# A Mamba-block kernel on one core: sixteen turns over the batches, in a loop or laid out in a row

**Trace summary.** The page is one execution under the profiler, slowest core; times in us unless marked ns, Lnnn a source line. Parts: engine busy times, 40 slices in busy tenths (PEclk is TensorE's granted clock), DMA queues, the critical chain, the costliest instruction groups (busy, mean ns, idle before and its releaser), DMA issues. The chain is left out here.

```text
span 4510.2 us, 51449 instructions
## 1 busy us (share of the span) xinstructions
PE 3849.7 (85%) x13824; PEld 1310.1 (29%) x13840; DVE 4007.9 (89%) x3073; ACT 2813.2 (62%) x3528; POOL 3428.0 (76%) x2086
## 2 busy tenths in 40 slices
PE   3788988889898898988989888898988989889886
PEld 2222323223232322323223232232323223232221
DVE  2589998998989899898998989989898998989997
ACT  3566666666666665666666666666666656666663
POOL 2587877877778777787777778777787877878775
PEclk8899998989889898998989989898998989989998
DMA  1657576675757657576665757757577575766764
GB/s 40 154 150 193 150 196 159 180 190 140 186 149 190 185 151 189 146 189 171 175 183 139 200 149 189 191 140 192 140 191 183 157 185 150 188 166 179 191 168 113
DMA packets 217782, 752.45 MB, mean 167 GB/s; under 512 B 27400, under 2 KB 28816, under 8 KB 213392
## 3 DMA queue, kind: packets, MB, share of 16 engines
q1 hardware_dynamic: 217488, 748.91, 63.9%
HBM read 639.75 MB, written 75.50 MB: 159 GB/s over the span
## 5 line engine op out<-in xcount | busy, mean ns | idle before, releaser
L592 POOL TENSOR_TENSOR state<-state,c_all 128x1024 f32<-128x1024 f32 x1024 | 2399.8, 2360 | 291.0 <-DVE state L953 266.1
L953 DVE TENSOR_TENSOR_SCAN state<-dtb,ub 128x1024 f32<-128x1024 f32 x1024 | 2340.4, 2286 | 54.9 <-DVE ub L944 7.8
L1182 PE MATMUL ub<-u,spr 64*128 64x512 f32 x4096 | 1270.1, 684 | 380.0 <-DVE state L953 356.4
L795 ACT ACTIVATE dtb<-dtb,a_neg 128x1024 f32<-128x1024 f32 x1024 | 1159.6, 1141 | 416.4 <-DMA dtb<-dt_scratch 359.6
L944 DVE TENSOR_TENSOR ub<-ub,b_all 128x1024 f32<-128x1024 f32 x1024 | 1243.9, 1215 | 160.0 <-PE ub L1182 115.8
L1182 PEld LDWEIGHTS ub<-u,spr 64*128 64x128 f32 x4096 | 352.1, 198 | 1200.8 <-DVE state L953 771.0
L1198 PE MATMUL yp<-state,gat 128*32 128x512 f32 x4096 | 588.5, 648 | 6.1 <-POOL state L592 6.1
L1047 PE MATMUL mb<-xs,wtap 128*128 128x512 f32 x512 | 274.2, 685 | 19.7 <-DMA xs<-xn 10.6
L643 ACT ACTIVATE e_x<-mb,ncb 128x512 f32<-128x512 f32 x128 | 88.0, 687 | 242.6 <-PE mb L1047 242.6
L511 POOL TENSOR_SCALAR e_x<-e_x 128x1024 f32<-128x1024 f32 x64 | 66.5, 1040 | 214.3 <-ACT e_x L643 213.0
L668 ACT ACTIVATE dt<-mb 128x512 f32<-128x512 f32 x128 | 75.8, 592 | 236.1 <-PE mb L1078 236.1
(11 more groups left out here) (143 smaller groups left out, 4827.1 us busy)
## 6 DMA issues: line engine op xcount, KB each, us to landing
dtb<-dt_scratch SPq DMA_DIRECT2D x1024, 512.0 KB, 4.8
xs<-xn SPq DMA_DIRECT2D x128, 256.0 KB, 5.1
b_all<-bc_scratch SPq DMA_DIRECT2D x64, 512.0 KB, 6.4
c_all<-bc_scratch SPq DMA_DIRECT2D x64, 512.0 KB, 7.7
xt<-in_x SPq DMA_DIRECT2D x16, 1024.0 KB, 6.5
x_scratch<-xt SPq DMA_DIRECT2D x16, 1024.0 KB, 6.7
dt_scratch<-dt SPq DMA_DIRECT2D x64, 256.0 KB, 3.5
dt_scratch<-dt SPq DMA_DIRECT2D x128, 128.0 KB, 3.7
```

Source lines behind the costliest of these rows:

```text
L592: pool.tensor_tensor(v, v, c_all[:, c % 2, :], ALU.mult).then_inc(gated, 1)
L795: act.activation(dtb[:, k, :], dtb[:, k, :], ACT.Exp, scale=a_neg[:, GROUP[g]:GROUP[g] + 1]).then_inc(decayed, 1)
L953: dve.tensor_tensor_scan(state[:, g % STATES, :], dtb[:, k, :], ub[:, g % 2, :], 0.0, ALU.mult, ALU.add).then_inc(scanned, 1)
L1182: last = pe.matmul(ub[:, g % 2, h * HALF:(h + 1) * HALF], spr[lo:lo + TURN, GROUP[g] % 8, :], u[lo:lo + TURN, c % 2, h * HALF:(h + 1) * HA ...
```

**Old kernel.**

| what | value |
| --- | --- |
| time, median of 3 runs | 4504.09 us |
| time of the profiled execution | 4512.19 us |
| its span | 4510.2 us |
| instructions in it | 51449 |
| VectorE (DVE) busy | 4007.9 us, 89% |
| TensorE (PE) busy | 3849.7 us, 85% |
| GpSimd (POOL) busy | 3428.0 us, 76% |
| ScalarE (ACT) busy | 2813.2 us, 62% |
| scan L953, 1024 times | 2340.4 us, 2286 ns each |
| multiply L944, 1024 times | 1243.9 us, 1215 ns each |
| instruction queues q8 and q14 | 2.26 MB and 1.28 MB moved |
| mean granted TensorE clock | 0.912 |

**Reference program.**

```python
x = x + codebook(_gn(x))      # nearest of 256 words per pixel, kept by a threshold
x = x + mamba_block(_gn(x))   # below; L = 1024 pixels, 4 chunks of 64 channels

xn = layer_norm(xf, norm_g, norm_b)
chunks = xn.reshape(B, L, 4, D_MODEL)...          # D_MODEL = 64
xz = einsum('bld,ed->ble', x, in_proj_w)          # xi, z: 128 channels each
xc = silu(causal_conv(xi) + conv_b)
dt, Bs, Cs = split(einsum('bld,ed->ble', xc, x_proj_w))
dt = softplus(dt @ dt_proj_w.T + dt_proj_b)
def step(h, inp):                                 # 128 channels x 16 states
    dA = exp(dt_t[:, :, None] * A)
    h = dA * h + (dt_t * x_t)[:, :, None] * B_t[:, None, :]
    y = einsum('bds,bs->bd', h, C_t)
y = (y + xc * D_param) * silu(z)
out = layer_norm(y @ out_proj_w.T + skip * chunks) @ proj_w.T + proj_b
```

**Modification.** On each of the five engines (the SyncE program that issues the transfers, GpSimd, ScalarE, VectorE, TensorE) the hardware loop over batches 1 to 14 becomes a loop of the program's generator. Its body is written out 14 times, with b a number, so the values of the waits and the source and target of the transfers are constants. The instructions that do the work, their order on each engine and their semaphores are those of before.

```diff
@@ sync
             turn(FIRST, 0)
-            with sp.Fori(1, NB - 1) as b:
+            for b in range(1, NB - 1):
                 turn(LOOP, b)
             turn(LAST, NB - 1)
@@ gpsimd
-            with pool.Fori(1, NB - 1) as b:
+            for b in range(1, NB - 1):
@@ scalar
-            with act.Fori(1, NB - 1) as b:
+            for b in range(1, NB - 1):
@@ vector
-            with dve.Fori(1, NB - 1) as b:
+            for b in range(1, NB - 1):
@@ tensor
-            with pe.Fori(1, NB - 1) as b:
+            for b in range(1, NB - 1):
```

**Outcome.** Faster: a run takes 1.7% less time than it did.

| | us |
| --- | --- |
| before, median of 4 runs | 4506.83 (4501.54 to 4519.06) |
| after, median of 4 runs | 4432.93 (4424.98 to 4433.96) |
| ratio | 0.9828, 95% interval 0.9805 to 0.9852 |

The laid-out kernel is 1.7% faster, 74 us. When the same kernel was measured again later, it had a ratio of 0.9861 (0.9845 to 0.9877), 4437.2 against 4501.8 us, so the gain is 65 to 74 us.

What follows compares the result with a forecast made beforehand. VectorE, busy 89% of the span, was taken to bound the turns. From 4504 us, 35 us for the jump's stops and a guessed 6 us were subtracted, giving 4463 us, range 4440 to 4483 us.

Steps and rivals of the forecast that it cites:

- The stops at the loop's jump: At the 13 jumps back between turns, VectorE's 2.7 us stops lie on the path and go: 35 us less.
- the way to the other side: Long straight code runs out of fetched instructions, 2.7 us at four places of 14 turns: 4620 us; slower by over 0.5%: 0.03.
- the second term of the sum: Units after a jump at about 3.53 us, and part of VectorE's 101.1 us wait for TensorE's spread: some 6 us, a guess.
- the register arithmetic: Ahead of every wait; looks hidden, 3.45 us from scan to scan in loop and LAST alike; nothing counted in steady units.
- the jump's aftermath: After a jump the next units run at about 3.53 us for a while; counted within the guessed 6 us.
- the body was fetched anew in each pass: Instruction queues moved 3.54 MB, about 69 bytes per executed instruction, so the loop's body seems refetched already and the traffic stays.
- VectorE has no slack there: At the jump between turns, VectorE's stop, 2.75 us at batch 8, lies on the path.

Runs made afterwards that it cites:

- run 14: Not a follow-up run: part of "the same body run 14 times", the loop's body executed once for each of batches 1 to 14.

**Why the prediction was right in direction and too small.**

**The mechanism was right.** The stops at the loop's jump were forecast to be 2.7 us each on VectorE, 13 of them, all on the path, and to go. They went: the units around the jump took 243.7 us before and 207.8 us after, summed over 14 turns, 35.9 us. They were the wait for the code at the loop's head: with a branch hint and everything else as before, the kernel took 4454.0 instead of 4504.6 us, the time from VectorE's branch to its next instruction went from between 4.3 and 5.0 us to 0.24 us, and the instruction queues moved 0.56 instead of 3.54 MB. Longer straight code, the way to the other side, cost nothing: the laid-out kernel has 0.3 us of unexplained stops before VectorE's multiply between 500 and 4150 us.

**The step that failed** is the second term of the sum, "some 6 us more" for all that is not the stop itself, with nothing counted for the register arithmetic. It measured 43 us by the spans of the two profiled runs (78.5 - 35.9), and 29 to 38 us by the medians of two sets of runs (65 to 74, less 36). It has three parts.

1. The register arithmetic was taken to be hidden, on the evidence of two scans 3.45 us apart in the middle of a turn. In the first seven units of each turn it is not: one register operation stands between VectorE's multiply and its scan, and they run at 3.53 us. The forecast had seen this pace and put it down to the jump's aftermath. It is 7 x 14 x 0.083 = 8 us at most, and it is there in a loop without a stop as well.
2. Registers on TensorE were not thought of. With the loop and its registers on TensorE alone, no stop left in it, the kernel took 4452.2 us, 15 to 20 us above the laid-out one, and just as much with the plain loop, 4454.6 us. How 32 ns operations on a sequencer come to cost this was not taken apart. Units 52 to 55 are slower in every kernel that has them (217 to 225 us against 210 to 215 us), and time at half clock in the middle turns went up from 435 to 500 us with them, so part of it may be the next point.
3. The rest goes with TensorE's granted clock. A stop of VectorE stops the whole relay, TensorE has less to do, its clock falls or stays down longer, and its tiles come late in units behind. That a stop does this is shown where nothing else disturbs: with 7.8 us of added work in the middle of 13 turns the clock fell right there in each of the 13, and never at that place without it, and the eight units behind grew by 22 us. At the seams the clock was down for 13.7 us each time before the change and for 3.4 to 10.2 us after it.

   How much the clock costs beside the stops at the seams is told by the kernel with the branch hint, which keeps all registers. Its time at half clock in the middle turns is 507 instead of 650 us, and these turns took 61.5 us less, 36 us for the stops and 26 us elsewhere; 20 us of that stand in units 12 to 15. There the clock fell for 10.2 us or more in 11 to 13 of the 14 turns in each of the six kernels that have 13 stops on VectorE or TensorE and nothing to fill them, and in 3 to 9 turns in each of the twelve others; these units took 337 to 343 us in the six and 313 to 333 us in the twelve, one profile each. How a stop at the seam brings on a fall 12 units later is not shown. In one and the same laid-out kernel units 12 to 15 took 24.8 us in the turns with such a fall and 21.7 us in those without; over units 8 to 15 it is 2.4 us, and over the whole turn 0.8 and 2.3 us in two profiles. With a 2.3 us scan added at the seam, no branch and no register, the kernel took 4472.3 us, 6 to 11 us more than the scans themselves, and six idle matmuls a turn around the seam brought it back to 4461.8 us, with 8 such falls instead of 11. The same six matmuls made the laid-out kernel 15 us faster, 4422.1 against 4437.2 us.

The main cause of the 74 us is therefore the jump on VectorE: with the plain loop on VectorE alone the kernel took 4500.8 us, with a hinted loop there 4432.9 us. About 36 us of it are the stops as the trace shows them. For the rest of what the jump costs, 15 to 26 us in the comparison that keeps the registers, what the stops do to TensorE's clock is the cause that the runs speak for; they do not price it apart. The parts do not add up: VectorE's plain loop alone costs 64 to 68 us and TensorE's registers alone 15 to 20 us, together more than the 65 to 74 us of the whole change. That a turn which has the fall already can't have it a second time may be the reason; no run tests it.

**The rest of the reasoning.** That the body was fetched anew in each pass held for the kernel before: laid out, where all code has to be fetched once, the queues moved 2.84 MB for 44302 instructions, 64 bytes each, against 69 before. That "VectorE has no slack there" held for the stop, and should have led to the question of what the engines behind it do meanwhile.

**What stays open.** Why the clock falls in units 12 to 15 in some turns and not in others. In the kernel before and in both profiles of the laid-out kernel, every turn with the fall had units 8 to 11 wholly at full clock, and all but one of those without it had 1.9 to 2.4 us at half clock there; in the other kernels this holds for most turns and not for all. Sixteen idle matmuls in the first ten units of each turn made most of these falls shorter (3.4 us), at the price of 33 us in all. The fall was not made to happen or stay away by itself.

**What to carry to other kernels.**

A stop of the bounding engine is worth more than its own length when another engine's clock depends on being kept busy: here 36 us of stops were worth 50 to 68 us, and most of what came on top stood 12 and more units behind the stop. Where equal turns differ by the clock alone, their difference over the whole turn is the price to put on such a fall; the units in which it happens show more (3.1 us against 0.8 to 2.3 us here). Where a long loop must stay, a hint on its closing branch gives most of what laying it out gives (51 of 65 to 74 us), and of several waits ahead of an instruction, the one on the engine's own last result should be written first.

**What the runs showed of the hardware.**

- A loop's closing branch took 4.3 to 5.0 us to the next instruction on VectorE and 3.0 to 5.3 us on ScalarE, but 0.27 to 0.32 us on GpSimd and 0.31 to 0.35 us on SyncE. Records a turn are, by the totals over 16 turns, about 396 and 367 on the first two, and 265 and 307 on the other two. With seven turns in the loop's body GpSimd took 3.12 us and SyncE 5.18 us over the one jump. The hint brought VectorE and ScalarE to 0.19 to 0.30 us, and TensorE's record of the branch from 4.0 to 4.7 us to 0.26 us or less.
- With the hint on all five loops the instruction queues moved 0.56 MB in the whole execution, without it 3.54 MB, for the same body run 14 times.
- A stop of VectorE brought TensorE's clock down: with 7.8 us of work added to VectorE in the middle of 13 turns the clock fell at that place for 6.8 or 10.2 us in each of the 13, and in none of the turns without it.
- TensorE's clock fell to half also where TensorE was busy. In batch 9 of the laid-out kernel it had been at full clock since 2572.6 us, and TensorE was busy for 9.6 of the 10.1 us before the clock fell at 2606.8 us; it stayed down for 10.2 us. This came in 7 of 14 equal turns of one kernel.
- One and the same VectorE multiply of 128 x 512 elements, with both operands and the result in SBUF, took about 668, 2840, 2825 and 679 ns in the four places where it stood at the end of a turn, nearly the same in each of 13 turns. GpSimd was at work all through the second and idle during the fourth. In the middle of a turn one reached 6044 ns. A scan with the same operands took 2266 to 2268 ns every time.
- Six idle matmuls a turn, doing nothing but keep TensorE busy, made a kernel faster by 15 us (4437.2 to 4422.1 us). With them the laid-out kernel is the fastest of this study.
